# The loop over four batches inside the loop over layers, written out in the program of four engines

### Which function is being tuned?

```python
h = x
for i in range(L):                                   # L = 4 layers, B = 4 batches in h
    qkv = h @ W_qkv[i]
    q, k, val = jnp.split(qkv, 3, axis=-1)           # 16 heads of 64
    ...
    kr = (r @ W_r[i]).reshape(s_len, H, DH)
    AC = jnp.einsum('bqhd,bkhd->bhqk', q + u, k)
    BD = jnp.einsum('bqhd,khd->bhqk', q + v, kr)
    prob = jax.nn.softmax((AC + BD) * inv_sqrt_d, axis=-1)
    vec = jnp.einsum('bhqk,bkhd->bqhd', prob, val).reshape(b, s_len, H * DH)
    h = layer_norm(h + vec @ W_o[i], ln1_g[i], ln1_b[i])
    ff = jax.nn.relu(h @ W_ff1[i] + b_ff1[i]) @ W_ff2[i] + b_ff2[i]
    h = layer_norm(ff, ln2_g[i], ln2_b[i])
return h
```

### What was edited?

On each of the four engines the inner loop becomes a loop of Python while the program is built, so that the text of four batches stands one after the other in the body of the loop over layers. `b` is then a number, no register: `it = l * B + b` keeps one register, and the tile that the text of a batch takes of `h_feat` for the next batch is fixed. `prev` stays a register, and the loop over layers stays a `Fori`.

```diff
@@ gpsimd
-                    with pool.Fori(0, B) as b:
+                    for b in range(B):
                         it = l * B + b
                         pool.wait_ge(s_w, tail_weights(it))
                         k_low(it, 0)
@@ scalar
-                    with act.Fori(0, B) as b:
+                    for b in range(B):
                         it = l * B + b
                         act.wait_ge(s_w, tail_weights(it))
                         q_high(it, 0)
@@ vector
-                    with dve.Fori(0, B) as b:
+                    for b in range(B):
                         it = l * B + b
                         ch = Chain(dve, s_ch, it * 2 * T)
                         dve.wait_ge(s_w, tail_weights(it))
@@ tensor
-                    with pe.Fori(0, B) as b:
+                    for b in range(B):
                         it = l * B + b
                         pe.wait_ge(s_split, (l + 1) * 3)
                         pe.wait_ge(s_w, tail_weights(it))
```

### What did one profiled run look like?

How to read it: one execution, slowest core, us unless ns; L and a number is a source line. 1 busy time by engine, 2 the same in 40 slices (tenths; PEclk the granted TensorE clock), 3 DMA queues, 4 the chain that set the end, 5 groups by cost and what they waited for, 6 DMA issues and landing times. The chain is left out here.

```text
span 2551.5 us, 45701 instructions
## 1 busy us (share of the span) xinstructions
PE 2445.7 (96%) x13516; PEld 1632.6 (64%) x13516; DVE 1759.7 (69%) x4418; ACT 1780.5 (70%) x3701; POOL 930.3 (36%) x806
## 2 busy tenths in 40 slices
PE   7999999999999999999999999999999999987998
PEld 3656566665666666665666666656666666656997
DVE  7767777676767676777767676767767777774224
ACT  5767777777868676777768687767767686843452
POOL 5434343433434343434344344434343433422000
PEclk8999999999999999999999999999999999997999
DMA  2000000001000000010000000000000000030000
GB/s 78 14 11 1 2 1 1 2 9 35 5 12 1 2 1 2 1 34 10 9 7 1 2 1 2 1 35 9 9 7 1 2 1 2 1 92 2 1 0 17
DMA packets 36409, 27.44 MB, mean 11 GB/s; under 512 B 10744, under 2 KB 32640, under 8 KB 35584
## 3 DMA queue, kind: packets, MB, share of 16 engines
q1 hardware_dynamic: 36096, 23.64, 3.2%
HBM read 22.59 MB, written 1.05 MB: 9 GB/s over the span
## 5 line engine op out<-in xcount | busy, mean ns | idle before, releaser
L738 DVE CUSTOM_DVE_ANT_0 prob<-bank,kr_bias 128x512 f32<-128x512 f32 x1024 | 695.8, 685 | 435.0 <-PE bank L922 424.2
L615 ACT ACTIVATE prob<-prob,neg_max 128x512 f32<-128x512 f32 x1024 | 737.3, 720 | 248.8 <-DVE neg_max L738 231.0
L526 POOL TENSOR_TENSOR k_lo<-k_sum,k_hi 64x512 fp32r<-64x512 f32 x512 | 653.7, 1277 | 516.3 <-DVE k_hi L731 486.1
L930 PE MATMUL bank<-ident,prob 128*128 128x128 f32 x4096 | 615.3, 273 | 1.8
L930 PEld LDWEIGHTS bank<-ident,prob 128*128 128x128 f32 x4096 | 502.1, 139 | 154.1 <-issue 20.7
L947 PE MATMUL bank<-prob_t,v_tok 128*64 128x512 f32 x2064 | 557.3, 622 | 3.2 <-issue 3.1
L921 PE MATMUL bank<-k_hi,q_st 128*128 128x512 f32 x1024 | 483.7, 472 | 0.0
L622 ACT ACTIVATE prob_t<-bank 128x512 f32<-128x512 f32 x512 | 301.6, 589 | 151.9 <-PE bank L930 149.2
L922 PE MATMUL bank<-k_lo,q_st 128*128 128x512 f32 x1024 | 402.5, 393 | 0.0
L745 DVE COPY prob_t<-bank 128x512 f32<-128x512 f32 x512 | 351.5, 686 | 37.3 <-PE bank L930 37.3
L921 PEld LDWEIGHTS bank<-k_hi,q_st 128*128 128x128 f32 x1024 | 192.9, 188 | 251.7 <-DVE neg_max L738 123.8
(11 more groups left out here) (173 smaller groups left out, 2905.5 us busy)
## 6 DMA issues: line engine op xcount, KB each, us to landing
prob_t<-in_L_attn_W_qkv SPq DMA_DIRECT2D x4, 1024.0 KB, 5.5
o_w<-in_L_attn_W_o SPq DMA_DIRECT2D x5, 512.0 KB, 3.8
f_w<-in_L_attn_W_ff SPq DMA_DIRECT2D x10, 256.0 KB, 2.7
kr_feat<-in_L_attn_W_r SPq DMA_DIRECT2D x4, 512.0 KB, 3.3
prob_t<-in_L_attn_W_qkv SPq DMA_DIRECT2D x4, 512.0 KB, 6.6
kr_bias<-in_L_ffn_W SPq DMA_DIRECT2D x1, 2048.0 KB, 8.7
kr_bias<-in_L_ffn_W SPq DMA_DIRECT2D x4, 512.0 KB, 9.7
h_tok<-in_L_attn_x SPq DMA_DIRECT2D x4, 256.0 KB, 4.0
```

Of the source, the lines that this page charges most:

```text
L526: pool.tensor_tensor(k_lo[to, p % 2, a, :], k_sum[r, :], k_hi[r, p % 2, a, :].bitcast(F32), ALU.subtract)\
L615: act.activation(prob[:, j % N_PROB, :], prob[:, j % N_PROB, :], ACT.Exp, scale=-1.0, bias=neg_max[:, j % N_PROB:j % N_PROB + 1], accum_ou ...
L738: dve.tensor_tensor_reduce(prob[:, j % N_PROB, :], psS[j % 3][:], kr_bias[:, 2 * w + a, :], -SCALE, 3e38, ALU.add, ALU.min, neg_max[:, j % ...
L930: mm = pe.transpose(psT[j % 2][:, n * P:(n + 1) * P], prob[:, j % N_PROB, n * P:(n + 1) * P], ident[:])
```

### How fast was the old version?

| | before |
| --- | --- |
| median of 3 runs (lowest to highest) | 2559.41 us (2556.31 to 2560.35) |
| span of the profiled execution | 2551.5 us, 45701 instructions |
| mean granted clock of TensorE | 0.979 of full speed |
| TensorE matmuls | 2445.7 us busy, 96% |
| ScalarE | 1780.5 us busy, 70% |
| VectorE | 1759.7 us busy, 69% |
| GpSimd | 930.3 us busy, 36% |

### Did it help?

Change in run time: -1.8%.

The kernel after takes 2515.4 us (median of 4 runs, 2507.84 to 2519.89) against 2559.88 us before (4 runs, 2556.31 to 2562.48): 0.9823 of the time before, 95% interval 0.9804 to 0.9841, so 44.5 us less. The profiled execution of after is the slowest of its four, with a span of 2518.1 us, 33.4 us under that of before. That of before, 2551.5 us, is a fast one: the 26 timed executions of that kernel that have a span on record have 2553.0 us and more. So the pair of profiles shows less than the medians do. The four runs of after go with TensorE's mean granted clock: 0.983 in the run of 2519.89 us, 0.987 in the two of 2515.3 and 2515.5, 0.991 in that of 2507.84.

The account below looks back on a forecast made before the run. The prediction took TensorE, busy 96% of the span, to bound the layers. Saving 31 us of the gaps and about 5 us of slow first matmuls and register work, it forecast 2523 us, range 2508 to 2535.

Parts of the forecast that it names:

- The direction, the place and the cause: Faster (chance 0.90 for over 0.2%), at TensorE's 12 waits before the key projection, 36.1 us, read as the inner loop's jump.
- the gap held all engines up: At a batch's start VectorE idles until the projection gives its sum, so the gap lies on the path of all engines.
- 0.4 us of each gap is left, 31 us are saved: Before the key projection, written out: the twelve jumps go, 36.1 - 12 x 0.4 = 31 us.
- what the first matmul waits for by semaphore: At the key projection: there before the gap or within about half a microsecond of its start, so 0.4 us stays.
- about 5 us in all may come back: After each gap: a few tenths of a microsecond of the 0.79 us first matmul, and some register work of the waits.
- a longer program costs nothing to read: Instruction queues: text nearly four times as long, but a batch's text is already streamed every round (3.80 MB), so nothing added.
- The way to the other side: Straight text outruns its fetch, 16 batches stall 8.0 us each: 92 us added, 2651 us; slower by over 0.2%: chance 0.05.

### Why was the prediction right, and where its terms were off?

The direction, the place and the cause were right. The main cause of the 44.5 us is the jump back at the end of the inner loop on TensorE: with TensorE's loop alone written out the kernel took 2521.65 us in place of 2559.79, with the three other loops alone written out 2561.18. Before, the branch of that jump kept TensorE's sequencer 3.4 to 4.9 us at each of twelve places, and 2.5 to 4.0 us of that were a gap in front of the batch's first matmul, 36.1 us in all.

That the gap held all engines up, so that what is behind it moves forward with it, was right. VectorE's and ScalarE's own jumps, of some 3 us, were nearly off the path: with them kept and TensorE's gone a round, from the first projection of the third batch to that of the fourth, took 131.44 us, with all of them gone 130.93.

The step "0.4 us of each gap is left, 31 us are saved" failed, in both directions. At eight places nothing is left: the projection starts under the last transposes, and a round fell from 134.54 us, the shortest before, to 130.93, by 3.6 us where the gap had been 2.5. At the four others, the second batch of each layer, 3.0 to 4.5 us are left, 13.7 us in sum. The prediction said that what the first matmul waits for by semaphore is there before the gap or within half a microsecond of its start; but at the second batch it waits for the layer's rows (gains, shifts and a bias), whose load is issued only when the first batch has done with the old ones. In the trace of before this load landed 1.5 to 2.0 us after the gap had begun, and the jump lay over the wait: the gap at that place was 3.77 us before and 3.04 after in the first layer. So the gaps of the profile fell by 36.1 - 13.7 = 22.4 us and not by 31; new waits for ScalarE at the head of a layer (11.0 us in place of 5.1), less some shorter ones, made that 18.4 us of idle time. With the wait put ahead of the first use of the rows, in the written-out kernel, the four gaps went and the time fell to 2492.55 us. In the kernel before, with all loops kept, the same move alone left 2558.19 us.

The step "about 5 us in all may come back" from slow first matmuls and register work was too small: TensorE's busy time fell by 15.0 us. The prediction counted the slow first matmul and not the slow clock behind it. Where a gap had dropped the clock to 1.2 GHz, the six matmuls of the two projections took 2.9 us, from 178.92 to 181.85; at a gap without it 1.7 us, from 876.36 to 878.03. The layers had 44.4 us at the lower clock before and 23.9 after; half of the difference, some 10 us, is what the clock cost, by this estimate. At eight places the projection now lies under the last 0.24 us of the transposes, some 2 us in all. The remaining 3 us stay open. Register work has little to do with it: TensorE's register operations in the traces went from 2,669 to 2,621, three fewer for each of the 16 batches, beside the branches.

That a longer program costs nothing to read was right, and even too careful: the instruction queues moved 3.01 MB in place of 3.80 (the page's 2.46 + 1.34 before, 1.93 + 1.08 after). The way to the other side, text that runs behind its fetch, did not occur: eight of twelve starts have no gap.

The sum came out close by luck, since the two errors lean against each other: 31 + 5 = 36 us forecast, 18.4 + 15.0 = 33.4 us in the profiled pair. The 11 us from there to the 44.5 us of the medians lie in the choice of the executions: the profiled one of after is the slowest of its four, 4.5 us above their median, and that of before, with a span of 2551.5 us, lies under the spans of all 26 timed executions that have one on record (2553.0 us and more). How much of that is the clock stays open: those 26 had mean clocks of 0.978 to 0.984 and the profiled one 0.979.

### What carries over to other kernels?

Look for the wait for "issue" at the first instruction of a loop's body, and for the duration of the branch itself: a jump back on the engine that bounds the kernel costs its gap and the slow clock that can follow (here 38 of the 44.5 us); on the engines that have slack it may cost almost nothing. When such a gap goes, ask which wait it covered: here a load for the middle of the batch was awaited at its head, and putting that wait at the first use was worth another 23 us, while with the jump kept it was worth nothing. Look at what else uses the transfers when the jump comes.

### What did the runs show of the hardware?

- The price of a taken branch went with the text that it goes back over: 3.4 us for TensorE over the text of a batch (some 940 instructions and nine packets of its instruction queue a round), 0.22 to 0.25 us over the loop of the experts in the same kernel (some 400 a round and no packet), and GpSimd's next instruction followed 0.2 us after its branch in its short inner loop before, 4.9 to 5.3 us after it once the body had been written out four times.
- The fetch after a jump competes with loads: with five loads of 64 KB in flight the branch took 4.6 to 4.9 us in the kernel before and up to 7.1 us in the kernel with only the three other loops written out; in a kernel that leaves that load out 3.4 to 3.9 us at all twelve places. What grew is the time until the first packet of the fetch began: 0.9 to 1.3 us after the branch without the load, 2.2 to 2.5 us with it in the kernel before.
- Gaps between long busy stretches were followed by a stretch at 1.2 GHz at some batches and not at others (granted clock 0.83 behind a gap of 2.53 us at 311 us, 1.00 behind one of 2.95 us at 873 us), with the same work before them. The layers had 44.4 us at the lower level in the kernel before, 23.9 in the kernel after, and 10.2 in the kernel in which no gap is left at a batch's start, all of these at the heads of layers, where the loop over layers still jumps.
